# Attention scores on two 64-row halves of TensorE, with packed queries and a maximum in two parts

## The chip, the cores and the metric

The kernel runs on one core of a Trainium2 chip. The metric is the device time of one execution in microseconds (us). The parts of the core that matter here are TensorE (matmuls, 128x128 array, with its own weight loads), VectorE, ScalarE, GpSimd, and SyncE, whose instructions start DMA transfers. They run in parallel, each in its own program order, and wait for one another through semaphores.

## The reference

One decoder layer on `x` (32, 128, 128) and a context (32, 120, 128): causal self attention, cross attention, both with 16 heads of 8 dimensions and a residual and layer norm behind, then a mixture of 8 experts of which each token takes 2.

```python
B, S, SE, D, H, FF, E, K = (2, 256, 256, 128, 16, 512, 8, 2)
HD = D // H
...
def _attn(q_in, k_in, v_in, wq, bq, wk, bk, wv, bv, wo, bo, causal):
    Bq, Sq, Dm = q_in.shape
    Sk = k_in.shape[1]
    Q = (q_in @ wq + bq).reshape(Bq, Sq, H, HD)
    Kp = (k_in @ wk + bk).reshape(Bq, Sk, H, HD)
    V = (v_in @ wv + bv).reshape(Bq, Sk, H, HD)
    scores = jnp.einsum('bqhd,bkhd->bhqk', Q, Kp) / jnp.sqrt(jnp.float32(HD))
    if causal:
        mask = jnp.tril(jnp.ones((Sq, Sk), bool))
        scores = jnp.where(mask, scores, -jnp.inf)
    a = jax.nn.softmax(scores, axis=-1)
    o = jnp.einsum('bhqk,bkhd->bqhd', a, V).reshape(Bq, Sq, Dm)
    return o @ wo + bo
...
x = _layernorm(x + _attn(x, x, x, ..., True), ln1_g, ln1_b)
x = _layernorm(x + _attn(x, encoder_output, encoder_output, ..., False), ln2_g, ln2_b)
x = _layernorm(x + _moe(x, router_w, router_b, e_w1, e_b1, e_w2, e_b2), ln3_g, ln3_b)
```

## The kernel before

The 32 batch elements are taken in 8 groups of 4 (`GB`). Attention is a software pipeline of stages, `(SELF, g)` and `(CROSS, g)` in turn: SELF g stands ahead of CROSS g - 1. `stages` writes the first and the last ones out and runs the middle ones, five pairs, in a loop. A stage has 4 batches `b` of 4 units `u`; a unit works on 4 heads. Every engine's program goes through the same units, and code of the form `if (b, u) == (2, 3)` hangs other work onto a unit.

**Two kinds of scores.** For softmax the kernel computes scores twice. *Natural* scores (queries in partitions, L562) are there for the row maximum alone: VectorE reduces them (L774) into `row_max`. *Transposed* scores (keys in partitions, L580) have the negative maximum added by extra rows of the same matmul; ScalarE takes their exponential into `probs` (L698), and for SELF GpSimd zeroes what is above the diagonal (L888). Then TensorE multiplies `probs` by values and by ones (L619, in four groups of 32 columns), VectorE divides (L811, L813), and TensorE applies `wo` (L627). For SELF the natural scores are added to a mask that a matmul of 128x512 writes first (L560). Natural scores run up to a stage ahead: in unit `(b, u)` of stage (CROSS, g) they are of batch b - 1 of (SELF, g + 2).

**Packed operands.** Queries and keys are split into three bf16 parts each, of which six products are kept (`SLOTS` = 6), so a head needs 6 x 8 = 48 contraction rows. `k_pack` holds two heads in 96 rows, and ones in rows 96 to 127. `q_diag` is block diagonal: for each pair of heads and each `c` (which head of the two), 48 of the 96 rows hold the head's queries and the other 48 are zero; rows 96 to 101 hold the three bf16 parts of the negative maximum, three for each head. A natural matmul takes 96 rows and one head; a transposed one 128 rows and two heads at once, 256 columns wide.

**The chain to the next group.** In unit (2,2) TensorE projects keys (L648), in (2,3) queries (L652). ScalarE writes the first bf16 part (L713, L718), VectorE the residual (L806, L824), ScalarE the second part, GpSimd the third (L920). SyncE stores the parts to DRAM in the six slots (L474) and reads them back into `k_pack` and `q_diag`, in two halves of two batches (`load_packed`, L489 and L493). The first natural matmul of that group, in unit (1,0) of the next stage, waits for half 0 (`packed`). The maximum takes a way of its own: `split_shift` on VectorE makes its parts (L754 to L760), TensorE turns them (L513), ScalarE copies (L686), SyncE moves them into the rows of `q_diag` (`shift_rows`, L426). On VectorE `split_shift` of one half stands in unit (2,3), directly ahead of the key residual, and that of the other in (0,3); on SyncE a call of `shift_rows` stands ahead of the store of the third key part.

At the start VectorE and GpSimd zero the two `q_diag` tiles and write the ones of `k_pack` (L742, L744, L867). `q_diag_self` is used again, late in attention, as the place where the early router stages its rows.

## Time and profile before

| | |
|---|---|
| median of 3 runs | 829.89 us (827.18 to 833.94) |
| span of the profiled execution | 828.4 us |
| TensorE matmuls busy | 583.3 us (70%) |
| VectorE busy | 486.5 us (59%) |
| GpSimd busy | 364.9 us (44%) |
| ScalarE busy | 302.2 us (36%) |
| natural scores SELF, 512 matmuls | 56.7 us busy, 29.6 us idle before |
| natural scores CROSS, 512 matmuls | 50.9 us busy, 18.6 us idle before |
| transposed scores, 256 + 256 matmuls | 52.2 + 54.6 us busy |
| row maxima on VectorE, 128 + 128 | 86.6 + 80.7 us busy |

The profile names an instruction by its line in the kernel, its engine, and the tiles it writes and reads. PE is TensorE's matmul side and PEld its weight loads, DVE is VectorE, ACT ScalarE, POOL GpSimd, SPq the DMA issues of SyncE. Busy time is time in which an instruction of that engine was under way; a matmul's record is longer than its share of a stream, since matmuls overlap in the array, so the distance between starts tells what a matmul costs. "Idle before" is the gap in front of an instruction, with what ended it.

### The profile page before, as it was taken

Reading aid. Unit: us, or ns where it says so; the run is one execution under the profiler, and the core shown is the slowest. Engines: PE = TensorE matmul, PEld = TensorE weight load, DVE = VectorE, ACT = ScalarE, POOL = GpSimd, SP = SyncE. Lnnn points to the kernel's source line nnn. Section 1 sums busy time; section 2 is a strip of 40 time slices with the busy share of each in tenths; the row PEclk is TensorE's granted clock in tenths of the full one; section 3 lists DMA queues with packets and bytes.
Section 4 is the critical chain, followed back from the end, with each engine's and each line's share of the span. In section 5 each row is a group of like instructions: output and inputs, shape, how many; then the busy total and the mean of one; then the engine's idle time right before and its main releaser. Section 6 shows DMA issues by size and latency. Waiting matters only on the chain. (4 is left out here: it accounts for less than half of the span.)

```text
span 828.4 us, 20993 instructions
## 1 busy us (share of the span) xinstructions
PE 583.3 (70%) x7302; PEld 457.1 (55%) x7355; DVE 486.5 (59%) x1236; ACT 302.2 (36%) x595; POOL 364.9 (44%) x429
## 2 busy tenths in 40 slices
PE   2677679878878878888978985732029999999000
PEld 0445457656656656665666764522019999999000
DVE  5545587777777777787778779537002222222295
ACT  2050345344344344344435463311004444444033
POOL 6060341451451441441443334867723555455176
PEclk9996899989989989999999998575559999999555
DMA  3524652572562572463464206119924444443352
GB/s 120 98 92 105 148 150 71 114 166 72 98 167 71 98 167 78 91 168 98 78 159 119 36 26 151 45 36 201 119 64 135 134 146 134 145 136 105 109 151 63
DMA packets 133513, 92.43 MB, mean 112 GB/s; under 512 B 25688, under 2 KB 125016, under 8 KB 133432
## 3 DMA queue, kind: packets, MB, share of 16 engines
q1 hardware_dynamic: 128888, 81.90, 40.8%
q0 software_dynamic: 4544, 9.35, 4.0%
q8 instruction: 64, 1.05, 0.6%
q14 instruction: 17, 0.14, 0.1%
HBM read 52.23 MB, written 38.19 MB: 109 GB/s over the span
## 5 line engine op out<-in xcount | busy, mean ns | idle before, releaser
L698 ACT ACTIVATE probs<-bank 128x512 f32<-128x512 f32 (+1 forms) x256 | 150.8, 595 | 189.0 <-PE bank L580 186.8
L888 POOL TENSOR_SCALAR_AFFINE_SELECT probs<-probs 128x512 f32<-128x512 f32 x128 | 79.9, 636 | 137.3 <-ACT probs L698 137.0
L774 DVE TENSOR_REDUCE row_max_self<-bank 128x4 f32<-128x512 f32 x128 | 86.6, 687 | 76.6 <-PE bank L562 75.9
L1224 POOL DMA_INDIRECT result_dram<-result,where x78 | 74.7, 957 | 88.5 <-DVE result L1204 72.7
L1183 ACT ACTIVATE hidden<-bank,b_all 128x256 f32<-128x256 f32 x156 | 65.0, 471 | 77.2 <-PE bank L1145 76.5
L774 DVE TENSOR_REDUCE row_max_cross<-bank 128x4 f32<-128x480 f32 x128 | 80.7, 650 | 19.7 <-PE bank L562 18.3
L562 PE MATMUL bank<-k_pack_self,q_diag_self 96*128 96x128 bf16 x512 | 56.7, 240 | 29.6 <-DMA q_diag_self<-q_dram 25.0
L1155 PEld LDWEIGHTS bank<-w_all,hidden 128*128 128x128 f32 x624 | 75.6, 192 | 2.0
L1145 PE MATMUL bank<-x_t,w 128*128 128x256 f32 x312 | 75.9, 387 | 0.0
L1155 PE MATMUL bank<-w_all,hidden 128*128 x624 | 75.8, 275 | 0.0
L619 PE MATMUL bank<-probs,head_ones 128*32 128x128 f32 (+1 forms) x2048 | 71.4, 282 | 0.0
L1204 DVE TENSOR_TENSOR result<-bank,b_all 128x256 f32<-128x256 f32 x39 | 16.5, 424 | 88.4 <-PE bank L1155 88.4
L811 DVE RECIPROCAL recip<-bank 128x128 f32<-128x128 f32 x64 | 60.6, 947 | 12.2 <-PE bank L619 12.2
L562 PE MATMUL bank<-k_pack_cross,q_diag_cross 96*128 96x120 bf16 x512 | 50.9, 225 | 18.6 <-DMA q_diag_cross<-q_dram 11.2
L1145 PEld LDWEIGHTS bank<-x_t,w 128*128 128x128 f32 x312 | 57.7, 195 | 6.6
L619 PEld LDWEIGHTS bank<-probs,head_ones 128*32 128x32 f32 (+1 forms) x2048 | 53.6, 112 | 12.9 <-issue 12.3
L562 PEld LDWEIGHTS bank<-k_pack_self,q_diag_self 96*128 96x128 bf16 x512 | 45.3, 109 | 26.1 <-issue 12.8
L580 PE MATMUL bank<-q_diag_cross,k_pack_cross 128*120 128x256 bf16 x256 | 54.6, 301 | 4.1 <-ACT probs L698 2.1
L562 PEld LDWEIGHTS bank<-k_pack_cross,q_diag_cross 96*128 96x128 bf16 x512 | 36.1, 102 | 38.2 <-issue 13.9
L580 PE MATMUL bank<-q_diag_self,k_pack_self 128*128 128x256 bf16 x256 | 52.2, 287 | 4.5 <-DMA q_diag_self<-max_t_self 4.2
L560 PE MATMUL bank<-mask,ident_b 128*128 128x512 bf16 x76 | 33.6, 442 | 26.9 <-DMA q_diag_self<-q_dram 13.4
L560 PEld LDWEIGHTS bank<-mask,ident_b 128*128 128x128 bf16 x128 | 13.5, 106 | 64.6 <-issue 52.3
(254 smaller groups left out, 1015.0 us busy)
## 6 DMA issues: line engine op xcount, KB each, us to landing
w<-in_L_xattn_e_w SPq DMA_DIRECT2D x39, 256.0 KB, 2.6
k_pack_self<-k_dram SPq DMA_DIRECT2D x16, 384.0 KB, 4.8
q_diag_self<-q_dram SPq DMA_DIRECT2D x32, 192.0 KB, 5.5
q_diag_cross<-q_dram SPq DMA_DIRECT2D x32, 192.0 KB, 6.1
k_pack_cross<-k_dram SPq DMA_DIRECT2D x16, 360.0 KB, 5.2
x_rows<-rows_dram SPq DMA_DIRECT2D x39, 129.0 KB, 2.2
q_dram<-q_parts_self SPq DMA_DIRECT2D x16, 256.0 KB, 2.5
q_dram<-q_parts_cross SPq DMA_DIRECT2D x16, 256.0 KB, 2.5
```

The source lines that it names most:

```text
L560: nc.tensor.matmul(bank[:], ident_b[:], mask[:].rearrange("p h k -> p (h k)"), start=True, stop=False)
L562: mm = nc.tensor.matmul(bank[:, i * keys:(i + 1) * keys], q_diag[k_][0:ROWS, 2 * u + i // 2, i % 2, b_ * SQ:(b_ + 1) * SQ], k_pack[k_][0:R ...
L580: mm = nc.tensor.matmul(t_bank[u % 2][0:KEYS[kind], i * 256:(i + 1) * 256].rearrange("p (c q) -> p c q", c=2), k_pack[kind][:, a, b * KEYS ...
L619: mm = nc.tensor.matmul(o_bank[b_ % 2][32 * j:32 * j + 32, VALUES if u == 1 else SUMS], lhs, probs[0:keys, b_ % 2, 4 * j + c], start=c == ...
L698: nc.scalar.activation(probs[0:keys, b % 2, 4 * u:4 * u + 4].rearrange("p h q -> p (h q)"), t_bank[u % 2][0:keys, :], ACT.Exp, scale=SCORE ...
L774: nc.vector.tensor_reduce(row_max[k_][:, b_, 4 * u:4 * u + 4], n_bank[u % 2][:, 0:4 * keys].rearrange("p (h k) -> p h k", h=4), AX.X, ALU. ...
L811: nc.vector.reciprocal(recip[:, b_ % 2], o_bank[b_ % 2][:, SUMS]).then_inc(recip_done[k_], 1)
L888: nc.gpsimd.affine_select(out=p, in_=p, compare_op=ALU.is_ge, fill=0.0, base=0, pattern=[[0, 4], [1, SQ]], channel_multiplier=-1).then_inc ...
L1145: nc.tensor.matmul(hb[2 * i + c // 2][:, c % 2 * BLK:(c % 2 + 1) * BLK], w1[i][:, c * 128:(c + 1) * 128], xt[i][:], start=True, stop=True) ...
L1155: mm = nc.tensor.matmul(yb[i][:, a * D:(a + 1) * D], hid[i][:, c, a * 128:(a + 1) * 128], w2[:, bass.ds(e, 1), c, :].rearrange("p a d -> p ...
L1183: nc.scalar.activation(hid[i][:, c, :], hb[2 * i + c // 2][:, c % 2 * BLK:(c % 2 + 1) * BLK], ACT.Gelu, bias=b1[:, bass.ds(e, 1), c]).then ...
L1224: nc.gpsimd.indirect_dma_start(result_dram, bass.IndirectOffsetOnAxis(ap=where[r][:, a:a + 1], axis=0), res[r][:, a, :], None).then_inc(pl ...
```

## The change

`q_diag` is replaced by `q_pack`, in which two heads stand one above the other: head `c` = 0 in rows 0 to 47 and `c` = 1 in rows 64 to 111; `k_pack` has the same form. Nothing is zeroed any more; rows 48 and 49, and 112 and 113, hold two bf16 parts of the negative maximum against ones in `k_pack` (`SHIFT` = 2). A natural matmul takes 48 rows of one half, a transposed one 50 rows of the other half and now one head, 128 columns wide, four to a unit instead of two. The two kinds are issued in turn, and the waits of both stand ahead of the first of them. Which heads a unit takes follows from its side (`group_heads`); `row_max` and `probs` are laid out accordingly. The maximum is split by two VectorE instructions instead of four. The key load becomes two transfers for one, the shift transfers have 2 rows instead of 3. VectorE writes the ones of `k_pack` in 32 rows of each half, so in four memsets; the memset on GpSimd goes. The early router stages in a tile of its own.

```diff
-ROWS = 2 * SLOTS * HD
-SHIFT = 3
+ROWS = SLOTS * HD
+HALF = 64
+SHIFT = 2
...
+def group_heads(u, c):
+
+    return [(2 * (4 * (u // 2) + i) + c) for i in range(4)]
+
+
+NAT_SIDE = (0, 1, 0, 1)
+PROB_SIDE = (1, 0, 1, 0)
+PROB_SLOT = {h: 4 * u + i for u in range(4) for i, h in enumerate(group_heads(u, PROB_SIDE[u]))}
...
-    q_diag = [q_diag_self, sb("q_diag_cross", [128, NP, 2, NT], bf16)]
+    q_pack = both("q_pack", [128, NP, NT], bf16)
...
-                r0 = ROWS + SHIFT * c
-                sp.dma_start(q_diag[kind][r0:r0 + SHIFT, :, c, cols],
+                r0 = HALF * c + ROWS
+                sp.dma_start(q_pack[kind][r0:r0 + SHIFT, :, cols],
                              max_t[kind][SHIFT * NP * c:SHIFT * NP * (c + 1), cols]).then_inc(shifted[kind][half], 16)
...
-                sp.dma_start(k_pack[kind][0:ROWS, :, kc],
-                             k_dram[kind].rearrange("(a r) s t -> (r s) a t", a=NP)[:, :, kc]).then_inc(packed[kind][half], 16)
+                for c in range(2):
+                    sp.dma_start(k_pack[kind][HALF * c:HALF * c + ROWS, :, kc],
+                                 k_dram[kind].rearrange("(a c i) s t -> c (i s) a t", c=2, i=HD)[c, :, :, kc]).then_inc(packed[kind][half], 16)
                 wait(sp, q_stored[kind], 16 * 4 * (n + 1))
                 for c in range(2):
-                    sp.dma_start(q_diag[kind][ROWS // 2 * c:ROWS // 2 * (c + 1), :, c, qc],
+                    sp.dma_start(q_pack[kind][HALF * c:HALF * c + ROWS, :, qc],
                                  q_dram[kind].rearrange("(a c i) s t -> c (i s) a t", c=2, i=HD)[c, :, :, qc]).then_inc(packed[kind][half], 16)
...
-                        for i in range(4):
-                            mm = nc.tensor.matmul(bank[:, i * keys:(i + 1) * keys],
-                                                  q_diag[k_][0:ROWS, 2 * u + i // 2, i % 2, b_ * SQ:(b_ + 1) * SQ],
-                                                  k_pack[k_][0:ROWS, 2 * u + i // 2, b_ * keys:(b_ + 1) * keys],
-                                                  start=k_ == CROSS, stop=k_ == CROSS or i == 3)
-                        mm.then_inc(nat_done[k_], 1)
...
-                        for i in range(2):
-                            a = 2 * u + i
-                            mm = nc.tensor.matmul(
-                                t_bank[u % 2][0:KEYS[kind], i * 256:(i + 1) * 256].rearrange("p (c q) -> p c q", c=2),
-                                k_pack[kind][:, a, b * KEYS[kind]:(b + 1) * KEYS[kind]],
-                                q_diag[kind][:, a, :, b * SQ:(b + 1) * SQ], start=True, stop=True)
-                        mm.then_inc(t_done[kind], 1)
+                    for i in range(4):
+                        if exists(nat[1]):
+                            r0, a = HALF * NAT_SIDE[u], 4 * (u // 2) + i
+                            mm = nc.tensor.matmul(bank[:, i * keys:(i + 1) * keys],
+                                                  q_pack[k_][r0:r0 + ROWS, a, b_ * SQ:(b_ + 1) * SQ],
+                                                  k_pack[k_][r0:r0 + ROWS, a, b_ * keys:(b_ + 1) * keys],
+                                                  start=k_ == CROSS, stop=k_ == CROSS or i == 3)
+                            if i == 3:
+                                mm.then_inc(nat_done[k_], 1)
+                        if main:
+                            r0, a = HALF * PROB_SIDE[u], 4 * (u // 2) + i
+                            mm = nc.tensor.matmul(t_bank[u % 2][0:KEYS[kind], i * SQ:(i + 1) * SQ],
+                                                  k_pack[kind][r0:r0 + ROWS + SHIFT, a, b * KEYS[kind]:(b + 1) * KEYS[kind]],
+                                                  q_pack[kind][r0:r0 + ROWS + SHIFT, a, b * SQ:(b + 1) * SQ], start=True, stop=True)
+                            if i == 3:
+                                mm.then_inc(t_done[kind], 1)
...
-        nc.vector.memset(q_diag[SELF][:].rearrange("p a c t -> p (a c t)").bitcast(fp32), 0.0).then_inc(consts, 1)
         for kind in (SELF, CROSS):
-            nc.vector.memset(k_pack[kind][96:128].rearrange("p a t -> p (a t)"), 1.0).then_inc(consts, 1)
+            for r0 in (32, 96):
+                nc.vector.memset(k_pack[kind][r0:r0 + 32].rearrange("p a t -> p (a t)"), 1.0).then_inc(consts, 1)
...
             nc.vector.tensor_copy(parts[0], top).then_inc(m_part[kind], 1)
-            wait(dve, m_part[kind], 3 * (2 * g + half) + 1)
-            nc.vector.tensor_tensor(rest, top, parts[0], ALU.subtract).then_inc(m_part[kind], 1)
-            wait(dve, m_part[kind], 3 * (2 * g + half) + 2)
-            nc.vector.tensor_copy(parts[1], rest).then_inc(m_part[kind], 1)
-            wait(dve, m_part[kind], 3 * (2 * g + half) + 3)
-            nc.vector.tensor_tensor(parts[2], rest, parts[1], ALU.subtract).then_inc(m_split[kind], 1)
+            wait(dve, m_part[kind], 2 * g + half + 1)
+            nc.vector.tensor_tensor(parts[1], top, parts[0], ALU.subtract).then_inc(m_split[kind], 1)
```

On TensorE, in units (1,0) and (1,1) of a CROSS stage, where natural scores are of SELF: `bank` is the PSUM bank written, L560 the mask, L562 the natural and L580 the transposed scores. Before:

```order
L560 MATMUL bank<-mask,ident_b 128x512
L562 MATMUL bank<-k_pack_self,q_diag_self 128x128 x4
L580 MATMUL bank<-q_diag_cross,k_pack_cross 120x256 x2
L560 MATMUL bank<-mask,ident_b 128x512
L562 MATMUL bank<-k_pack_self,q_diag_self 128x128 x4
L580 MATMUL bank<-q_diag_cross,k_pack_cross 120x256 x2
```

Now, the first of these units and the mask of the second (L570 the mask, L585 natural, L593 transposed scores):

```order
L570 MATMUL bank<-mask,ident_b 128x512
L585 MATMUL bank<-k_pack_self,q_pack_self 128x128
L593 MATMUL bank<-q_pack_cross,k_pack_cross 120x128
L585 MATMUL bank<-k_pack_self,q_pack_self 128x128
L593 MATMUL bank<-q_pack_cross,k_pack_cross 120x128
L585 MATMUL bank<-k_pack_self,q_pack_self 128x128
L593 MATMUL bank<-q_pack_cross,k_pack_cross 120x128
L585 MATMUL bank<-k_pack_self,q_pack_self 128x128
L593 MATMUL bank<-q_pack_cross,k_pack_cross 120x128
L570 MATMUL bank<-mask,ident_b 128x512
```

Six matmuls of a unit have become eight, and a natural one on one half is followed by a transposed one on the other, in another bank.

On VectorE, at the start of the program up to the first splits of the maximum (L774 reduces, L754 to L760 split). Before:

```order
L742 MEMSET q_diag_self 128x4096
L744 MEMSET k_pack_self 32x4096
L744 MEMSET k_pack_cross 32x4096
L806 SCALAR_TENSOR_TENSOR k_res<-bank,bk_self,k_parts_self 128x512
L824 SCALAR_TENSOR_TENSOR q_res<-bank,bq_self,q_parts_self 128x512
L774 TENSOR_REDUCE row_max_self<-bank 128x4 x2
L796 TENSOR_TENSOR v_wide_self<-bank,bv_rows_self 128x16x8 x4
L774 TENSOR_REDUCE row_max_self<-bank 128x4 x6
L754 CAST max_parts_self<-row_max_self 128x4x8
L756 TENSOR_TENSOR max_rest<-row_max_self,max_parts_self 128x2x2x8
L758 CAST max_parts_self<-max_rest 128x4x8
L760 TENSOR_TENSOR max_parts_self<-max_rest,max_parts_self 128x4x8
```

Now:

```order
L757 MEMSET k_pack_self 32x4096 x2
L757 MEMSET k_pack_cross 32x4096 x2
L814 SCALAR_TENSOR_TENSOR k_res<-bank,bk_self,k_parts_self 128x512
L832 SCALAR_TENSOR_TENSOR q_res<-bank,bq_self,q_parts_self 128x512
L782 TENSOR_REDUCE row_max_self<-bank 128x4 x2
L804 TENSOR_TENSOR v_wide_self<-bank,bv_rows_self 128x16x8 x4
L782 TENSOR_REDUCE row_max_self<-bank 128x4 x6
L766 CAST max_parts_self<-row_max_self 128x4x8
L768 TENSOR_TENSOR max_parts_self<-row_max_self,max_parts_self 128x4x8
```

Ahead of the first key residual stand four memsets where three stood, and a split has two instructions where it had four.

## Rows read from the trace of the kernel before

**Rows 1.** Windows: us, busy us of each engine, granted clock, DMA share, GB/s.
```profile
107.50:499.00 391.50, 327.83 (x5092) 244.32 (x5136) 300.93 (x709) 175.97 (x321) 146.84 (x186) 0.93 0.45 108
```

**Rows 2.** Waits from 260.9 to 322.4: who waited for whom, us, times, longest.
```profile
PE bank L562 <- DMA q_diag_self<-q_dram: 4.4, 1, 4.4
```

**Rows 3.** Timeline of TensorE's matmuls: start us, us, engine, line, tiles, count.
```profile
261.66 0.39 PE L562 MATMUL bank<-k_pack_self,q_diag_self 96*128 96x128 bf16 x4
261.89 0.38 PE L580 MATMUL bank<-q_diag_cross,k_pack_cross 128*120 128x256 bf16 x2
262.11 0.38 PE L560 MATMUL bank<-mask,ident_b 128*128 128x512 bf16 x1
262.32 0.39 PE L562 MATMUL bank<-k_pack_self,q_diag_self 96*128 96x128 bf16 x4
...
265.10 0.38 PE L580 MATMUL bank<-q_diag_cross,k_pack_cross 128*120 128x256 bf16 x2
265.42 1.08 PE L619 MATMUL bank<-probs,head_ones 120*32 120x128 f32 x32
266.43 0.39 PE L560 MATMUL bank<-mask,ident_b 128*128 128x512 bf16 x1
```

**Rows 4.** Windows, columns as in rows 1: the pair of stages, and stretches A and C.
```profile
260.90:322.40 61.50, 50.13 (x773) 37.14 (x780) 46.55 (x109) 26.04 (x48) 23.14 (x29) 0.92 0.48 113
277.60:290.30 12.70, 11.01 (x190) 8.19 (x191) 11.59 (x30) 5.12 (x11) 6.16 (x10) 1.00 0.17 35
306.30:320.50 14.20, 13.81 (x195) 11.06 (x197) 8.75 (x22) 5.69 (x10) 1.27 (x2) 0.82 0.29 48
```

**Rows 5.** Timeline of TensorE's matmuls, in brackets the idle time before.
```profile
288.93 1.12 PE L648 MATMUL bank<-src_t_self,wk_self 128*128 128x512 f32 x2
...
306.33 0.64 PE L562 MATMUL bank<-k_pack_self,q_diag_self 96*128 96x128 bf16 x4 [4.35 <-DMA q_diag_self<-q_dram]
```

**Rows 6.** Timeline of TensorE's matmuls: fp32 ones without column groups.
```profile
278.14 1.03 PE L595 MATMUL bank<-wv_cross,src_t_cross 128*120 128x128 f32 x8
```

**Rows 7.** One line's weight loads: duration ns min/median/max, first and last start.
```profile
L562 PEld LDWEIGHTS bank<-k_pack_self,q_diag_self x512: 95/98/153, 25.4 to 453.9; 96*128 96x128 bf16 x171
L580 PEld LDWEIGHTS bank<-q_diag_cross,k_pack_cross x256: 129/135/225, 115.8 to 543.8; 128*120 128x120 bf16 x128
```

**Rows 8.** Groups of VectorE, whole span: count | busy us, mean ns | idle before.
```profile
L756 DVE TENSOR_TENSOR max_rest<-row_max_cross,max_parts_cross 128x32 f32<-128x32 f32 x16 | 9.4, 588 | 0.6
L758 DVE CAST max_parts_self<-max_rest 128x32 bf16<-128x32 f32 x16 | 4.8, 302 | 0.5
L758 DVE CAST max_parts_cross<-max_rest 128x32 bf16<-128x32 f32 x16 | 4.7, 296 | 0.5
L756 DVE TENSOR_TENSOR max_rest<-row_max_self,max_parts_self 128x32 f32<-128x32 f32 x16 | 4.3, 271 | 0.6
```

**Rows 9.** Timeline of VectorE: the first two steps of a split.
```profile
291.00 0.18 DVE L754 CAST max_parts_cross<-row_max_cross 128x32 bf16<-128x32 f32 x1
291.21 0.19 DVE L756 TENSOR_TENSOR max_rest<-row_max_cross,max_parts_cross 128x32 f32<-128x32 f32 x1
```

**Rows 10.** Timeline of SyncE's DMA issues between projection and load.
```profile
294.29 1.51 SPq L426 DMA_DIRECT2D q_diag_cross<-max_t_cross  x2
...
299.45 0.33 SPq L489 DMA_DIRECT2D k_pack_self<-k_dram  x1
300.40 0.83 SPq L493 DMA_DIRECT2D q_diag_self<-q_dram  x2
```

**Rows 11.** Timeline of the start: VectorE, ScalarE, TensorE.
```profile
10.36 0.69 ACT L713 ACTIVATE k_parts_self<-bank,bk_self 128x512 bf16<-128x512 f32 x1 [2.17 <-PE bank L648]
10.37 3.47 DVE L744 MEMSET k_pack_cross<- 32x4096 bf16 x1 [0.80 <-issue]
13.88 0.75 DVE L806 SCALAR_TENSOR_TENSOR k_res<-bank,bk_self,k_parts_self 128x512 f32<-128x512 f32 x1
...
25.41 0.58 PE L560 MATMUL bank<-mask,ident_b 128*128 128x512 bf16 x1 [13.38 <-DMA q_diag_self<-q_dram]
```

22 lines of the change are left out of this document (9 added, 13 removed).

## The prediction

> **What bounds the kernel now.** I first cut the span into windows. The steady part of attention (107.5 to 499 us) takes 391.5 us with TensorE busy for 327.8, VectorE 300.9, and a mean granted clock of 0.93 [rows 1]; routing, experts and output behind it are not touched. No engine is full, so the view that decides is the one of waits, taken over one pair of stages (260.9 to 322.4, one SELF and one CROSS stage, 32 units; 7 such pairs run with both natural and transposed scores in every unit). There TensorE waits once, 4.4 us, for the packed queries of the next SELF group to land [rows 2].
>
> The timeline of TensorE, third, gives a unit's price: natural scores 0.23 us (four matmuls, 261.66 to 261.89), transposed scores 0.22, the mask's matmul 0.21, so 0.66 for a SELF unit and 0.45 for a CROSS one [rows 3]. The pair is a ring of four stretches. (A) From the first natural matmul of CROSS to the key projection of SELF, VectorE is busy for 11.59 of 12.70 us (277.6 to 290.3), so VectorE sets the pace [rows 4]. (B) From the projection at 288.93 to the natural matmul at 306.33, 17.4 us, it is a chain: projection, ScalarE, VectorE's residual, ScalarE, GpSimd, store, load, and it ends in the 4.35 us wait [rows 5]. (C) From 306.3 to 320.5, where the next projection starts, TensorE is busy for 13.81 of 14.20 us and VectorE for 8.75, so TensorE paces [rows 4], first at 1.2 GHz (four matmuls take 0.64 us where they took 0.39) [rows 3, 5]. (D) From there to the next first natural matmul of CROSS, the same chain as B runs, but TensorE comes as late as the data: the DMA wait occurs only once in the pair [rows 2].
>
> **The change, part by part.**
>
> *Halves side by side.* Natural and transposed matmuls alternate on two 64-row halves, each with 48 or 50 rows. The bounds are no overlap (eight matmuls, 8 x 0.055 = 0.44 us, as now) and full overlap (four pairs, 0.22 us). The nearest row is that of probabilities by values, whose matmuls sit in four 32-column groups: 32 records start within 1.01 us (the weights part by sums takes the same), 0.032 each, where plain fp32 matmuls of 128 columns take 1.03 us for 8 records, 0.129 each: four groups do run side by side [rows 3, 6]. I take overlap, with 0.25 us instead of 0.22, since the weights of the CROSS transposed matmuls (120 columns) load in 135 ns against 98 for 128 columns, and there are now four such loads per unit instead of two [rows 7].
>
> *A new cost: changing the array's split.* From the transposed pair at 265.10 to the column-grouped matmuls at 265.42 pass 0.32 us, where the same pair is followed by a mask matmul after 0.22 (261.89 to 262.11) [rows 3]. So entering another split costs about 0.10. Such changes are made 4 times in a batch of four units now. With halves and the full-array mask matmul alternating, a SELF batch has 10, a CROSS batch 5. Bounds: 0 if halves need no such change, 0.10 as measured; I take 0.10, the only row there is. The Trainium skill (TensorEngine Tiling (Array Packing), Key Properties) says that changing the tiling mode, unlike changing the tile, drains TensorE; the trace agrees for the column split with its 0.10 us, and by that rule the halves pay it too. That rule is what speaks against this change; without it the SELF units would gain 0.15 us more each.
>
> Sum per unit: SELF 0.21 + 0.25 + 6 x 0.10 / 4 = 0.61 against 0.66, a gain of 0.05; CROSS 0.25 + 0.10 / 4 = 0.28 against 0.45, a gain of 0.17. All SELF units' gain falls into C and D, where TensorE paces; the large gain of the CROSS units falls into A and B, where VectorE and the chain pace, and is worth nothing there. C has 7 units: 7 x 0.05, more for those at 1.2 GHz where the matmuls take twice the time, 0.5 in all. D has 10 units, some at 1.2 GHz after the branch: 0.6 in all, and the data must come as much earlier (it does, next point).
>
> *The maximum in two parts.* Per half group two of four small VectorE instructions go. All of them together are 9.4 + 4.3 + 4.8 + 4.7 = 23.2 us in 32 splits, 0.73 each [rows 8]; where nothing slows them they start 0.21 apart [rows 9], so 0.42. One split stands in stretch A: 0.6. One stands right ahead of the key residual, at the head of the chain in B and D. Behind it everything moves up: ScalarE, GpSimd, the store of the last part, the load at 299.45 [rows 10]. In B that is 0.6 (bounds 0.4 and 1.2; the upper one if the two transfers of the maxima, 1.51 us at 294.29 for 3 rows each and ahead of that store on SyncE's queue, become cheaper at 2 rows). The transfers themselves stay: the same bytes in the same 512-byte runs. The keys now take two issues for one; SyncE has 0.6 us to spare between 299.78 and the query loads at 300.40 [rows 10], so this costs nothing; without that gap it would be 0.4.
>
> *Joined waits.* Natural matmuls now stand behind the wait for the exponentials and for the shifted maxima, and VectorE's reductions behind them. ScalarE is busy for 26.04 of 61.50 us [rows 4], so its exponentials are seldom late, and the rest waits for a shift transfer in a few units; I count nothing, at most one unit's natural scores, 0.2 us, in a pair.
>
> *The start.* The zeroing of the two diagonal tiles goes (on VectorE and on GpSimd), but the ones in `k_pack` are written by four VectorE instructions instead of two. So VectorE makes four memsets for three: it is done at 13.84 now, with 3.47 each and 0.8 between, and would then be at 18.1. The first key residual stands right behind (13.88) though its input is ready at 11.05 (ScalarE, 10.36 and 0.69), and TensorE waits 13.38 us for that chain [rows 11]. Nothing hides it: plus 4.3 (bounds 3.5 and 4.4). In the first stages natural matmuls run alone, with a split change at either side and no partner; part at 1.2 GHz, part under VectorE's reductions: plus 1.0.
>
> *Sum.* A 0.6 + B 0.6 + C 0.5 + D 0.6 = 2.3 us per pair, 16.1 in 7 pairs; 1 us for the splits in the other stages; minus 5.3 at the start: 11.8 us less. From this execution's own 828.4 us that gives 816.6. Its span is 1.5 under the median of the runs shown (829.89), within their scatter; I predict 817 us.
>
> **The rivals.**
>
> *The halves don't overlap (slower).* Its place is every unit: a SELF unit would be 0.21 + 0.44 + 0.15 = 0.80 against 0.66. The 17 units of C and D lose 2.4 us, A and B keep their 1.2: plus 1.2 per pair, 8.4 in 7 pairs; with 5.3 for the start and 1 less for the other splits 12.7: 841. It decides from the point where a pair of matmuls takes 0.09 us instead of 0.06: then C and D lose 17 x 4 x 0.027 = 1.9 us per pair, 12.9 in all, more than the 11.8 forecast. For it: no row of this trace has row halves. Against: the column groups [rows 3]. Chance 0.14. The Trainium skill (TensorE: Matmul & The Clock Gate, Part 3) gives 3.07 times for four row tiles, from which I estimate 1.5 times for two, 0.07 us for a pair; no row here shows that.
>
> *More time at 1.2 GHz.* TensorE works less and pauses more, and behind the pause of 4.35 us it is at 1.2 GHz [rows 5]. If one more stretch of four units in C or D falls to 1.2 GHz, each costs about another 0.4 to 0.6 us where TensorE paces, 2 in all at most and 1.5 with the waits among them, 10 in 7 pairs: 827; two such stretches would be slower than before, 838. Chance 0.13, of which 0.04 is for the slower side.
>
> *The chain doesn't shrink.* If the loads' landing is set by the DMA queues rather than by their issue (299.45 to 306.33 is 6.9 us), B and D give nothing, and A and C are left: 1.1 x 7 = 7.7 and 1 for the other splits, against 5.3: 825. Chance 0.15.
>
> *The chain shrinks more.* If the shift transfers fall to half and halves need no split change, B gives 1.2, C and D 1 to 1.5 each, 4.5 per pair with A, 31.5 and 1 less, 5.3 more: 801. Chance 0.10.
>
> The forecast itself, 810 to 823, has 0.48.
>
> **How the numbers follow.** One per cent (8.3 us, bound 821.6) is about what a measurement can tell from no change. Faster: 0.44 of the forecast and the 0.10 of the larger gain, 0.54. Within 1%: the rest of the forecast 0.04, the chain 0.15, the clock 0.09: 0.28. Slower: 0.14 + 0.04 = 0.18. The range reaches from 806 to 838: it leaves out half of the larger gain and most of the case without overlap, below 2 in 10.
>
> **What would show it.** Right: natural and transposed matmuls start in pairs a few ns apart, with some 0.06 us from pair to pair; about 0.10 us of gap on both sides of a mask matmul; VectorE's first residual near 18.2 and the first mask matmul near 29.7; the pair of stages at 59 us instead of 61.5; the wait for the packed queries no shorter than now, since TensorE comes earlier too. Wrong: matmul starts 0.055 apart one after the other through a unit; a start that is not later; a pair of stages at 61 us with the same engine idle elsewhere.

## The result, and the profile after

The changed kernel takes 848.26 us (median of 4 runs, 839.81 to 862.36) against 828.53 us before; the ratio is 1.021, with an interval of 1.013 to 1.029. It is slower, where 817 was forecast, and outside the range of 806 to 838. Ratios here and below leave out slow executions, those over 1.5% above the fastest of their kernel, such as the one of 862.36 us; without it the median is 846.55, 18 us above before. The profiled execution took 839.8 us, span 838.0; that is the fastest of the four, so the trace shows only 9.6 of the 18 us. Run once more unchanged, it gave 844.83 us. From the page of after:

```profile
span 838.0 us, 22011 instructions
PE 576.0 (69%) x7813; PEld 435.5 (52%) x7867; DVE 473.3 (56%) x1173; ACT 300.6 (36%) x595; POOL 362.3 (43%) x428
```

To see where the time went, cut both traces at the same events: first mask matmul, second and third key projection of SELF, the eighth one (five pairs on), and VectorE's division (`heads_t`) of the batches 61 and 64, the last of attention. Windows of after, columns as in [rows 1]:

```profile
0.00:29.40 29.40, 4.91 (x9) 1.94 (x10) 15.32 (x7) 4.53 (x7) 9.62 (x21) 1.00 0.43 115
29.40:60.20 30.80, 27.72 (x268) 15.88 (x270) 15.50 (x29) 7.58 (x14) 7.65 (x12) 1.00 0.26 46
60.20:116.30 56.10, 41.50 (x478) 25.67 (x477) 28.84 (x62) 16.33 (x29) 17.28 (x25) 0.73 0.61 122
116.30:413.60 297.30, 231.41 (x4185) 161.90 (x4221) 221.51 (x502) 129.20 (x235) 113.88 (x144) 0.91 0.56 116
413.60:538.90 125.30, 98.16 (x1620) 72.36 (x1624) 93.22 (x227) 55.14 (x105) 55.53 (x64) 0.85 0.40 87
538.90:558.40 19.50, 16.84 (x226) 12.55 (x226) 6.05 (x16) 4.69 (x9) 13.79 (x15) 0.54 0.16 52
558.40:838.00 279.60, 155.46 (x1042) 145.21 (x1042) 92.89 (x333) 83.12 (x197) 144.57 (x150) 0.77 0.48 122
```

And the same stretches of before:

```profile
0.00:25.40 25.40, 4.90 (x8) 1.92 (x10) 11.85 (x6) 4.53 (x7) 13.04 (x22) 1.00 0.50 136
25.40:53.40 28.00, 22.37 (x247) 14.83 (x248) 16.50 (x33) 7.49 (x14) 7.50 (x12) 0.94 0.28 49
53.40:107.50 54.10, 39.98 (x445) 27.55 (x444) 29.72 (x66) 16.32 (x29) 17.37 (x25) 0.81 0.53 126
107.50:410.80 303.30, 250.72 (x3864) 185.59 (x3900) 230.92 (x540) 130.37 (x235) 113.15 (x144) 0.92 0.49 115
410.80:536.30 125.50, 100.43 (x1496) 75.28 (x1500) 98.15 (x246) 55.69 (x105) 58.03 (x67) 0.89 0.35 89
536.30:548.40 12.10, 9.67 (x212) 7.10 (x212) 6.02 (x16) 4.71 (x9) 9.05 (x11) 0.99 0.16 53
548.40:828.40 280.00, 155.23 (x1042) 144.83 (x1042) 93.36 (x333) 83.12 (x197) 146.77 (x153) 0.77 0.48 122
```

Read the second column. The start costs 4.0 + 2.8 + 2.0 = 8.8 us, the five pairs give back 6.0 (59.5 us a pair for 60.7), the next stretch 0.2, and the last three batches, where transposed scores run without partner on the other half, cost 7.4: 16.84 us of TensorE's work for 9.67 at a granted clock of 0.54 for 0.99. Experts and output are unchanged.

The start itself, timeline rows of VectorE and TensorE of after [rows 11]:

```profile
14.85 3.47 DVE L757 MEMSET k_pack_cross<- 32x4096 bf16 x1 [0.91 <-issue]
18.35 0.75 DVE L814 SCALAR_TENSOR_TENSOR k_res<-bank,bk_self,k_parts_self 128x512 f32<-128x512 f32 x1
29.39 0.59 PE L570 MATMUL bank<-mask,ident_b 128*128 128x512 bf16 x1 [17.39 <-DMA q_pack_self<-q_dram]
29.90 0.61 PE L585 MATMUL bank<-k_pack_self,q_pack_self 48*128 48x128 bf16 x4
30.44 0.61 PE L570 MATMUL bank<-mask,ident_b 128*128 128x512 bf16 x1
```

Four memsets and the residual at 18.35 for 13.88, as forecast; and then a row worth a look: mask and natural matmuls alternate every 0.54 us, some 1.08 for a unit. This is the 1.2 GHz level (0.32 apart at 2.4 GHz, below), and it lasts until 55.0 us; in before the matmuls are at 2.4 GHz from 31.5. The clock column doesn't show this: the trace has no clock record ahead of the first change, and the column then reads 1.00.

The unit inside a pair of stages, timeline of TensorE of after [rows 3]:

```profile
318.24 0.39 PE L570 MATMUL bank<-mask,ident_b 128*128 128x512 bf16 x1
318.56 0.23 PE L585 MATMUL bank<-k_pack_self,q_pack_self 48*128 48x128 bf16 x1
318.56 0.26 PE L593 MATMUL bank<-q_pack_cross,k_pack_cross 50*120 50x128 bf16 x1
318.63 0.22 PE L585 MATMUL bank<-k_pack_self,q_pack_self 48*128 48x128 bf16 x1
318.67 0.22 PE L593 MATMUL bank<-q_pack_cross,k_pack_cross 50*120 50x128 bf16 x1
...
318.93 1.08 PE L632 MATMUL bank<-probs,v_wide_cross 120*32 120x128 f32 x32
```

The halves overlap: natural and transposed start together, 0.06 us from pair to pair. The mask's matmul is followed after 0.32 us where it was 0.21: the change of the split, 0.11. It lies inside the mask's record of 0.39 us, so it counts as busy time and not as idle. So the mechanism on which the forecast rested is there, and the kernel is slower all the same.

### The profile page after: what moved, and what is told of

It reads as the page before. It is cut to its first block and busy times, and to the rows that moved or that the text cites. A ratio compares the mean times of both kernels' runs of the same rounds, so it can differ in the third digit from the quotient of the medians.

```text
span 838.0 us, 22011 instructions
## 1 busy us (share of the span) xinstructions
PE 576.0 (69%) x7813; PEld 435.5 (52%) x7867; DVE 473.3 (56%) x1173; ACT 300.6 (36%) x595; POOL 362.3 (43%) x428
## 3 DMA queue, kind: packets, MB, share of 16 engines
q8 instruction: 66, 1.08, 0.6%
## 5 line engine op out<-in xcount | busy, mean ns | idle before, releaser
L585 PE MATMUL bank<-k_pack_self,q_pack_self 48*128 48x128 bf16 x512 | 59.2, 246 | 55.2 <-DMA q_pack_self<-q_dram 30.1
L632 PE MATMUL bank<-probs,head_ones 128*32 128x128 f32 (+1 forms) x2048 | 74.7, 291 | 0.0
L585 PE MATMUL bank<-k_pack_cross,q_pack_cross 48*128 48x120 bf16 x512 | 49.3, 227 | 30.2 <-DMA q_pack_cross<-q_dram 16.4
L819 DVE RECIPROCAL recip<-bank 128x128 f32<-128x128 f32 x64 | 60.7, 948 | 14.4 <-PE bank L632 14.4
L593 PE MATMUL bank<-q_pack_cross,k_pack_cross 50*120 50x128 bf16 x512 | 58.3, 246 | 2.4 <-ACT probs L711 2.4
L632 PEld LDWEIGHTS bank<-probs,head_ones 128*32 128x32 f32 (+1 forms) x2048 | 56.1, 116 | 7.1 <-issue 1.3
L585 PEld LDWEIGHTS bank<-k_pack_self,q_pack_self 48*128 48x128 bf16 x512 | 33.3, 105 | 50.3 <-issue 41.9
L585 PEld LDWEIGHTS bank<-k_pack_cross,q_pack_cross 48*128 48x128 bf16 x512 | 29.8, 100 | 55.5 <-issue 21.1
L593 PE MATMUL bank<-q_pack_self,k_pack_self 50*128 50x128 bf16 x512 | 51.7, 233 | 0.3 <-ACT probs L711 0.3
L570 PEld LDWEIGHTS bank<-mask,ident_b 128*128 128x128 bf16 x128 | 13.1, 102 | 74.7 <-issue 61.3
L570 PE MATMUL bank<-mask,ident_b 128*128 128x512 bf16 x75 | 35.5, 473 | 18.2 <-DMA q_pack_self<-q_dram 17.4
```

The costliest lines, as they stand in the source:

```text
L570: nc.tensor.matmul(bank[:], ident_b[:], mask[:].rearrange("p h k -> p (h k)"), start=True, stop=False)
L585: mm = nc.tensor.matmul(bank[:, i * keys:(i + 1) * keys], q_pack[k_][r0:r0 + ROWS, a, b_ * SQ:(b_ + 1) * SQ], k_pack[k_][r0:r0 + ROWS, a, ...
L593: mm = nc.tensor.matmul(t_bank[u % 2][0:KEYS[kind], i * SQ:(i + 1) * SQ], k_pack[kind][r0:r0 + ROWS + SHIFT, a, b * KEYS[kind]:(b + 1) * K ...
L632: mm = nc.tensor.matmul(o_bank[b_ % 2][32 * j:32 * j + 32, VALUES if u == 1 else SUMS], lhs, probs[0:keys, b_ % 2, PROB_SLOT[4 * j + c]], ...
L819: nc.vector.reciprocal(recip[:, b_ % 2], o_bank[b_ % 2][:, SUMS]).then_inc(recip_done[k_], 1)
```

## The experiments

Times are medians; before's own median, taken anew beside each run, lay between 827.5 and 830.8 us. Each diff is against the kernel named.

**The changed kernel again**, unchanged.

> The changed kernel once more, nothing altered, as the measure for the runs beside it. Its recorded execution was 838.0 us at a mean clock of 0.84 and its median 848, so executions differ. Theory A (units with one kind of scores alone keep TensorE at 1.2 GHz): 840 to 850, 1.2 GHz from the first mask matmul to past 50 us and from about 516 to 550 us again. Theory B (chance differences between executions): near 828, and the clock in those stretches differs from the first record.

844.83 us, ratio 1.022 [1.015, 1.028]. The loss is real, and TensorE is at 1.2 GHz up to 61.2 us and from 515.2 to 542.5, much as theory A has it. This number is the base for what follows.

**The maximum in two parts alone**, on the kernel before.

```diff
-SHIFT = 3
+SHIFT = 2
-            nc.vector.tensor_tensor(rest, top, parts[0], ALU.subtract).then_inc(m_part[kind], 1)
-            nc.vector.tensor_copy(parts[1], rest).then_inc(m_part[kind], 1)
-            nc.vector.tensor_tensor(parts[2], rest, parts[1], ALU.subtract).then_inc(m_split[kind], 1)
+            nc.vector.tensor_tensor(parts[1], top, parts[0], ALU.subtract).then_inc(m_split[kind], 1)
```

> The kernel before with the maximum in two bf16 parts alone (two VectorE instructions fewer per split, 2 rows per shift transfer). Forecast by the terms A and B of the prediction: 1.2 us per pair of stages and as much of D, 10 us in all, about 818. If the chain is set by the DMA queues: under 3 us.

815.20 us, 0.983 [0.978, 0.988]. This part is worth 13.6 us, so packing costs about 30 on top of it.

**The keys by two transfers**, on that kernel: `k_pack` read in two pieces of 48 rows.

> The kernel before with the maximum in two parts (815.2 us) and one thing more: the packed keys are read by two transfers of 48 rows instead of one of 96. If this piece of the change costs, the landing behind the CROSS query load, 5.65 us after its issue with one transfer and 6.5 in the changed kernel, moves to 6.5, the stretch from the CROSS key projection to the first natural matmul grows by 0.5 to 1 us in each of 7 pairs, and the time is 819 to 823. If the transfers only take a gap of SyncE's queue, as the prediction had it: 815.

814.98 us for 815.20. The second issue costs nothing, as the prediction had it.

**The memsets made cheap**, on the changed kernel: the same ones written as fp32 words.

```diff
-                nc.vector.memset(k_pack[kind][r0:r0 + 32].rearrange("p a t -> p (a t)"), 1.0)
+                nc.vector.memset(k_pack[kind][r0:r0 + 32].rearrange("p a t -> p (a t)").bitcast(fp32), TWO_ONES)
```

> Only the four memsets are cheaper: the ones are written as pairs, 2048 fp32 elements for 4096 bf16. The first key residual should start at about 11.5 us instead of 18.35, the first mask matmul at about 23 to 25 instead of 29.39. If the start is the loss, 6 us come back of those lost (about 840). Theory A: 4 to 6 us come back, but the stretches at 1.2 GHz stay, so it is still slower than the kernel before.

839.06 us for 844.83, ratio to before 1.009 [1.005, 1.014]. Half as many elements in all four memsets, the first mask matmul at 23.8 us for 29.4, and 5.8 us gone. The prediction had put 4.3 of loss on the two more memsets.

**The idle half filled**, on the changed kernel: where natural or transposed scores run alone, four matmuls with an unused result run on the other half.

> In each unit that has only one kind of scores, four more matmuls are issued on the other half, in turn with it; their result is overwritten unread. The number of changes of the array's split stays. Theory A: TensorE goes to 2.4 GHz in the first stages and in the last one, a unit of natural scores alone takes 0.7 us instead of 1.08, and 8 to 12 us come back (about 832 to 838). Rival (the changes of split themselves, or the pauses, hold the clock down): the clock stays at 1.2 GHz there and the time is that of the changed kernel or more.

843.14 us for 844.83, no difference clear of noise (ratio to before 1.016 [1.011, 1.022]). TensorE first reached 2.4 GHz at 34.0 us instead of 55.0 (31.5 before), and the third key projection started at 111.1 us for 116.3, but the gain was gone behind the start: the five pairs took 311.4 us for 297.3.

That the filling raised the clock is not shown. The next two kernels leave the same halves idle and reach 2.4 GHz at 34.3 and 34.7 us. Timeline of TensorE of the first of them, apart, in the stage where natural scores run alone:

```profile
33.64 0.63 PE L570 MATMUL bank<-mask,ident_b 128*128 128x512 bf16 x1
...
34.56 0.39 PE L570 MATMUL bank<-mask,ident_b 128*128 128x512 bf16 x1
```

**The halves one after the other**, on the changed kernel: four natural matmuls, then the transposed ones' wait, then four transposed (apart); the same with both waits ahead (blocks).

> The changed kernel (845 us) with the two kinds of matmuls not in turn: the four natural ones first, then the waits of the transposed ones, then those. No overlap of the halves is left, the waits are apart again, the changes of the array's split stay. If the overlap brings what the trace of the changed kernel shows (0.2 us in a unit with both kinds, in stretch A 1 us per pair): 852 to 858. If the joined waits are what costs: faster than the changed kernel, 838 or less.

> As the run called apart, but with the waits of both kinds joined ahead of the natural matmuls, as in the changed kernel. Its distance to apart is the price of the joined waits alone: 0 to 2 us by the prediction (under 0.2 us in a pair), 8 us or more if they are the main loss.

848.84 and 849.12 us, ratios to before 1.020 [1.013, 1.027] and 1.022 [1.014, 1.030]. The waits joined or apart make no difference, as forecast. But these runs don't show what the overlap is worth, because they didn't remove it. Timeline of TensorE of apart, where L574 (natural) stands four times in the program before L594 (transposed):

```profile
320.73 0.28 PE L574 MATMUL bank<-k_pack_self,q_pack_self 48*128 48x128 bf16 x1 [0.36 <-issue]
320.74 0.36 PE L594 MATMUL bank<-q_pack_cross,k_pack_cross 50*120 50x128 bf16 x1
320.81 0.31 PE L574 MATMUL bank<-k_pack_self,q_pack_self 48*128 48x128 bf16 x1
320.89 0.28 PE L594 MATMUL bank<-q_pack_cross,k_pack_cross 50*120 50x128 bf16 x1
```

They start in turn although they were issued in blocks. The changed kernel run again has 1.022, so no gain of issuing them in turn by hand is shown.

**The two-part kernel with its memset made cheap** (best).

> The kernel before with the maximum in two parts and the ones of the key tiles written as 2048 fp32 elements instead of 4096 bf16 ones. The third memset should end at about 10.5 us instead of 13.84, and the first key residual start at 11.1 (its input is ready then): 2.7 us less than 815.2, so 812.

811.96 us, 0.980 [0.975, 0.985], as expected.

**A change of the split, and the same matmul without one**: one column by zeros, added between mask and natural matmuls in three of four SELF units of the two-part kernel; over 64 rows (drain) or 128 (full).

```diff
+                            if u < 3:
+                                nc.tensor.matmul(bank[:, 0:1], ident_b[0:64, :], mask[0:64, 0, 0:1], start=False, stop=False)
```

> The kernel with whole-array scores and the maximum in two parts (815.2 us), with one more matmul of one column in three of the four units of a SELF batch, between the mask matmul and the natural ones. It reads 64 of the array's 128 rows and adds zeros to the first column of the bank, so that the result stays as it was. It brings the array's split into halves and back into a kernel that has none: six more changes of the split per SELF batch, as many as packing brought there, and nothing else of packing. Theory 1 (the changes of the split cost more in their place than the 0.10 us each that the prediction took, and are most of what packing costs): 192 changes in the run, 835 to 850 us. Theory 2 (they cost 0.10 us and lie beside other work in most stretches; the loss of packing is the clock at the start and in the natural-only stages): 815 to 825 us.

> The same one-column matmul at the same 96 places, but over all 128 rows, so that the array's split does not change: what the additional instruction costs by itself. Both theories: the 815.2 us of the kernel without it, plus at most 96 x 0.06 us, 815 to 821 us. The difference to the kernel with the 64-row matmul is then the price of the changes of the split; if this kernel too lies at 835 or above, the additional matmul and its weight load are what costs, and the split is not.

810.62 and 797.72 us. The pair gives the net price: 192 changes for 12.9 us, 0.067 each. The executions lie at 807 to 811 and at 794 to 801, so by their scatter the 12.9 is good to some 5 us. Timelines of TensorE, drain first, then full:

```profile
252.14 0.38 PE L560 MATMUL bank<-mask,ident_b 128*128 128x512 bf16 x1
252.45 0.17 PE L562 MATMUL bank<-mask,ident_b 64*128 64x1 bf16 x1
252.56 0.40 PE L564 MATMUL bank<-k_pack_self,q_diag_self 96*128 96x128 bf16 x4
```

```profile
253.76 0.38 PE L560 MATMUL bank<-mask,ident_b 128*128 128x512 bf16 x1
253.98 0.17 PE L562 MATMUL bank<-mask,ident_b 128*128 128x1 bf16 x1
254.01 0.38 PE L564 MATMUL bank<-k_pack_self,q_diag_self 96*128 96x128 bf16 x4
```

0.31 and 0.11 for 0.22 and 0.03: 0.09 on the way in and 0.08 on the way back. Windows over the five pairs, drain first, then full:

```profile
105.20:386.90 281.70, 251.50 (x3964) 179.44 (x3960) 219.65 (x500) 130.35 (x235) 113.47 (x144) 0.96 0.51 121
105.30:379.60 274.30, 240.97 (x3964) 179.32 (x3960) 219.58 (x500) 128.93 (x235) 113.17 (x144) 0.96 0.52 124
```

Here lie 120 of the changes. TensorE is busy for 10.5 us more, 0.088 a change, and idle for 3.1 less: the price stands in busy time, and a part of it is taken out of waits. But both kernels are faster than the one without the matmul (815.2). Additional work had made the kernel 17 us faster, which neither theory had.

**Both start edits together** (memfill).

> The changed kernel with both edits tried apart: the constant rows set by fp32 pairs (839.1 us alone), and idle halves filled in the units of one kind (843.1 us alone, against 844.8 without either), which brought TensorE to 2.4 GHz at 34 us. Theory 1 (split changes): the filling gives nothing that stays, 837 to 840 us. Theory 2 (clock at the start and in stages of one kind): the gains add, the first six key projections begin about 8 us sooner than in the changed kernel, and the time is 826 to 834 us.

840.11 us, 1.014 [1.008, 1.021]. The gains don't add. The third key projection starts at 105.6 us for 116.3 in after, the eighth at 413.5 for 413.6: what was won at the start is lost over the pairs.

What sets drain and full apart from all the others stands in the view of DMA queues, in the row of the queue that loads instructions. From 212 to 430 us (in the loop): transfers, MB, share; in this order before, after, full.

```profile
q8 instruction: 31, 0.51, 1.1%
```

```profile
q8 instruction: 33, 0.54, 1.2%
```

```profile
q8 instruction: 2, 0.03, 0.1%
```

Most kernels load their code anew in each pass of the loop; full and drain don't. What it costs stands in the trace of before right behind [rows 3], timeline of TensorE:

```profile
266.88 0.38 PE L580 MATMUL bank<-q_diag_cross,k_pack_cross 128*120 128x256 bf16 x2
270.16 0.40 PE L560 MATMUL bank<-mask,ident_b 128*128 128x512 bf16 x1 [2.90 <-issue]
```

The loop branches back there, and TensorE stands still for 2.90 us with nothing to wait for ("issue"). The groups of TensorE from 212 to 430 us have it too, last column: before, then after.

```profile
L560 PE MATMUL bank<-mask,ident_b 128*128 128x512 bf16 x26 | 11.4, 440 | 8.6 <-issue 8.6
```

```profile
L585 PE MATMUL bank<-k_pack_self,q_pack_self 48*128 48x128 bf16 x208 | 22.9, 238 | 30.7 <-issue 14.5 <-DMA q_pack_self<-q_dram 13.7 <-DVE row_max_self L782 0.2
```

A transfer is 16.4 KB (0.51 MB in 31). The Trainium skill (Runtime: NRT & Kernel Launch, Instruction fetch mechanics) says the same from the other side: engines fetch code in blocks of 16 KiB, 256 instructions, TensorE holds 128 KiB, and a taken branch to a block outside the window held has to wait for it. That section gives the window as two blocks; in the runs below TensorE branches back over seven without a load, and the measurement decides. A pass of TensorE's loop has 1647 instructions before and 1783 after. If it stays where it lies within seven blocks, then its first instruction's place in a block decides, and that is moved by anything ahead of the loop. So:

**100 more instructions ahead of the loop**, on the kernel before: waits on a semaphore that has long been there, in the idle time before the first mask matmul; and 17, 33 or 50 of them on the two-part kernel.

```diff
+            if isinstance(g, int) and (kind, g) == (CROSS, -2):
+                for _ in range(2 * PAD):
+                    pe.wait_ge(first_in, FIRST_LOADS)
```

(Two such waits make one instruction.)

> The kernel before, with 100 more instructions on TensorE ahead of the loop: waits on a semaphore that has long been there, put into the idle time before the first mask matmul. Nothing in the loop is changed. Theory 1 (the loop's code is loaded anew in each pass or not, by where it begins in blocks of 16 KB, 256 instructions; the faster kernel's loop began 66 instructions later): about 18 code transfers between 107 and 499 us for the 53 of before, passes of the loop 3 to 5 us shorter, 808 to 816 us. Theory 2 (the gain of the 128-row matmul came from the matmul itself, by clock or weight loads): 826 to 832 us and 53 transfers.

> The kernel with the maximum in two parts (815.2 us) with 17 such waits. By theory 1 there is one place between 1 and 66 at which the code transfers fall from 54 to about 18 and the time from 815 to about 798 us; 17 lies ahead of it with 3 chances in 4. Theory 2: 815 us and 54 transfers.

> The same with 33 waits. Theory 1: even chances of 18 transfers and about 798 us, or 54 and 815. Theory 2: 815 us and 54 transfers.

> The same with 50 waits. Theory 1: 18 transfers and about 798 us with 3 chances in 4; and of the three kernels those with fewer waits than the place of the switch have 54 transfers, all others 18. Theory 2: 815 us and 54 transfers.

| kernel | code transfers, 107 to 499 us | us | ratio to before |
|---|---|---|---|
| before_p100 | 17 | 804.30 | 0.968 [0.964, 0.972] |
| twopart_p17 | 52 | 825.88 (one run) | |
| twopart_p33 | 52 | 824.68 (one run) | |
| twopart_p50 | 53 | 825.54 | 0.994 [0.990, 0.998] |

The kernel before becomes 26 us faster by waits that do nothing. The three others still load (so the switch lies above 50 waits, where the expectations gave 3 chances in 4 to a place below), and are 10 us slower than with none (815.2): as long as code is loaded, its place matters as well (two of the three are single executions). Timeline of TensorE of twopart_p50 behind the branch:

```profile
257.34 0.38 PE L584 MATMUL bank<-q_diag_cross,k_pack_cross 128*120 128x256 bf16 x2
261.08 0.60 PE L564 MATMUL bank<-mask,ident_b 128*128 128x512 bf16 x1 [3.35 <-issue]
264.28 0.61 PE L566 MATMUL bank<-k_pack_self,q_diag_self 96*128 96x128 bf16 x4 [2.59 <-issue]
```

A second stall, right behind the third instruction of the pass: a block ends there. In twopart_p33 it comes 17 instructions later. So in the kernel before the pass begins 53 instructions ahead of a block's end, and the changed kernel's, by the code ahead of it, 105.

**The changed kernel with 108 more instructions**: begins 3 behind a block's start, ends 6 ahead of the seventh's end.

> The changed kernel with 108 more instructions (waits that are long fulfilled) on TensorE ahead of the loop. A pass is 1783 instructions here and 1647 in the kernel before; 7 blocks of 256 are 1792. By the stall of 3.2 us after the third instruction of a pass in the run with 50 waits, the loop of the kernel before begins 53 instructions ahead of a block's end, and so the changed kernel's 105 ahead of one; with 108 it begins 3 behind a block's start and ends 6 ahead of the end of the seventh. Theory 1 (code stays where a pass lies within seven blocks): about 18 code transfers between 107 and 499 us, no stall behind the branch, and a time 15 to 26 us below the changed kernel's, 820 to 830 us: packing still costs 15 to 25 us against before_p100 (804.3 us), by the changes of the split, the start and the clock. Theory 3 (the whole loss of packing is code transfers): 800 to 806 us. If seven blocks are not what counts: 53 transfers and 840 to 850 us.

839.58 us, 1.014 [1.009, 1.019]; 18 transfers, none from 220 to 440 us. The place was right to within nine instructions. The gain is 5 us on 844.83, not 15 to 26, and the two ratios' intervals overlap. At its start the mask matmuls still take 0.61 us at 48.8 us (1.2 GHz), where before_p100's take 0.39 from 30.7 us on. So code loads are not what makes the changed kernel slow: with them out of both, the whole change costs 35 us against before_p100.

**The start repaired and the code in place** (memfill with 65 more instructions, which is the same place), and **the fastest version** (best with 100).

> The changed kernel with the constant rows set by fp32 pairs, idle halves filled in the stages of one kind, and its loop at the same place in a block as in after_p108 (its code ahead of the loop is 299 instructions longer, which is 43 beyond a whole block, so 65 more for 108). Theory A (the start is where packing loses, by memsets and clock): the first pass ends some 10 us sooner than after_p108's and the time is 824 to 830 us. Theory B (what is won at the start is lost again, as in the fill run, since TensorE's clock is lower in the passes too): 833 to 840 us. In both about 18 code transfers between 107 and 499 us.

> Whole-array scores, the maximum in two parts, the constant rows set by fp32 pairs (812.0 us so far), and 100 long-fulfilled waits ahead of the loop, so that its code stays. The three gains were 13.6 us (maximum in two parts), 3 us (memset) and 26 us (code, on the kernel before) or 17 us (code, on the two-part kernel, by the 128-row matmuls). If they add: 785 to 797 us.

823.48 us, 0.994 [0.990, 0.997], and 795.36 us, 0.960 [0.956, 0.965]. With the code in place the two start edits are worth 16 us on after_p108's 839.6, where they were worth 5 with code loads: the third key projection starts 10 us sooner (107.4 for 117.6) and the five pairs keep that, and the last three batches take 12.4 us for 19.9. Theory A comes true but for half a microsecond.

This is the cleanest comparison of packed and whole-array scores: the maximum in two parts, cheap memsets and code in place in both (the filled halves are in the packed kernel alone), and packing costs 823.5 - 795.4 = 28.1 us. The same pair with code loads in both, memfill and best: 840.1 - 812.0 = 28.1. Windows over the five pairs, memfill_p65, then best_p100:

```profile
107.40:400.40 293.00, 232.18 (x4185) 164.95 (x4221) 221.08 (x500) 128.96 (x235) 113.12 (x144) 0.91 0.56 116
```

```profile
101.90:372.10 270.20, 233.27 (x3865) 175.91 (x3901) 219.31 (x500) 128.95 (x235) 113.35 (x144) 0.97 0.53 126
```

These two executions are 33.0 us apart, and 22.8 of that lie here. TensorE is busy for the same time in both, 232 and 233 us. The overlap takes work out; 140 changes of the split (28 in each of five pairs) put back 12.3 us by the price of 0.088, and a granted clock of 0.91 for 0.97 and more weight loads (4221 for 3901) stand beside them. VectorE, ScalarE and GpSimd work the same. But TensorE is idle for 60.8 us instead of 36.9. What it waits for, memfill_p65 first (L605 is the natural matmul), then best_p100 (L567):

```profile
PE bank L605 <- DMA q_pack_self<-q_dram: 23.8, 5, 6.5
PE bank L605 <- DMA q_pack_cross<-q_dram: 14.1, 5, 3.5
```

```profile
PE bank L567 <- DMA q_diag_self<-q_dram: 16.7, 5, 4.4
PE bank L567 <- DMA q_diag_cross<-q_dram: 9.5, 5, 2.2
```

That is 11.7 of the 23.9 us, and waits for the transfers of the maxima (6.6 for 2.1) make it 16.2. Yet the second query load of half 0 is issued as soon behind the key projection as in best_p100 (10.3 us in both, SELF); the natural matmul starts 6.0 us behind that issue for 5.0, and for CROSS 5.1 for 4.6 (medians). So the loads land later. The pages show it for all transfers: packets, MB, share of the span, of the two-part kernel with keys by two transfers (span 813.0), and of memfill_p65 (span 821.9):

```profile
q1 hardware_dynamic: 128824, 81.64, 42.1%
q1 hardware_dynamic: 128824, 81.64, 45.9%
```

As many packets and bytes hold the queues for 377 us instead of 342. All nine packed kernels have this, 364 to 378 us, and none of the eleven with whole-array scores, 336 to 343. Two key transfers for one don't bring it; which part of the packed layout does was not tried.

## Why the prediction was wrong

Its steps in their order:

- **Overlap of the halves: right.** Pairs 0.06 us apart (0.25 us per unit taken). The rival without overlap fell, though its time (841) is near the one measured.
- **A change of the split, 0.10: right for one (0.09 and 0.08 in the drain rows, 0.11 in after), wrong in what it does.** 192 changes cost 12.9 us in the pair of runs; packing brings 28 per pair of stages by the prediction's own count (6 more in a SELF batch, 1 in a CROSS one), 224 in all: 15 us by that price. The prediction set them off against the overlap in C and D and found a small gain left; there was a loss.
- **C minus 0.5, D minus 0.6, and with them minus 2.3 per pair: the step that failed.** After has 59.5 us a pair for 60.7, minus 1.2. The two-part maximum alone has 58.7 (293.5 us for five), so the halves cost 0.8 a pair where they were to give 0.5 (C's; 1.1 with D's). By stretches, sums of the five pairs, before, two parts alone, after: A 59.9, 57.0, 55.0; B 84.4, 81.4, 82.9; C 69.9, 65.6, 67.7; D 89.1, 89.5, 91.7 (of which the stalls at the branch make 11.3, 13.3 and 13.8). So the halves gain 2.0 in A, where the prediction gave them nothing, and lose 1.5, 2.1 and 2.2 in B, C and D. With the code in place they lose in all four: 6.2, 6.4, 6.5 and 3.8 (memfill_p65 against best_p100). These are single executions. Seven pairs were counted; five passed between the marks used here, and the rest of the attention (125.5 and 125.3 us) gave nothing.
- **B, the chain, minus 0.6 per pair: right for the maximum in two parts** (0.6 in that kernel), but after has only 0.3, for the halves take the rest back.
- **The maximum in two parts: right.** 13.6 us alone. A's and B's 0.6 and D's, in seven pairs, with the 1 us for the other stages, make 13.6 too; the expectation of the run said 10, so the exact match is in part luck.
- **Two issues for the keys at nothing, joined waits at nothing: right** (0.2 us in two_loads; apart and blocks 0.3 apart).
- **The start, plus 4.3: right.** First mask matmul at 29.39 (29.7 forecast, 25.41 before). **Natural matmuls alone, plus 1.0: far too small.** The next two stretches cost 2.8 + 2.0, with TensorE at 1.2 GHz until 55.0 us. The idle half does not explain that level by itself: with the same natural matmuls alone it ended at 34.3 and 34.7 us in apart and blocks, and at 60.4 and 61.2 in after_p108 and the repeated run. **The counterpart at the end**, transposed matmuls alone at a clock of 0.54, was left out: plus 7.4 in this execution. That stretch took 19.4 to 19.9 us in five of six packed kernels without filling, 12.1 in the repeated run, and 12.1 to 12.4 in the three with filled halves.
- **The rival of more time at 1.2 GHz** (827, or 838 for its worse case, 0.13) looked behind the DMA waits in C and D. More time at 1.2 GHz there was, at the start and the end; through the pairs the clock was 0.91 for 0.92 in after.

In numbers of this execution: the pairs and the other stages were to give 17.1 us and gave 6.2, the start was to cost 5.3 and cost 8.8, and the end cost 7.4 of nothing forecast.

What no part of the prediction saw: the last row of [rows 3] starts at 266.43, and at 267.26 begins the 2.90 us stall of the branch. The next rows of that timeline, or the queue of code loads, would have led to a cost 26 us large that had nothing to do with scores. It did not make this prediction wrong, since both kernels load their code in every pass, but it could have, in either direction: the change moved the loop by 204 instructions and made it 136 longer.

**What stays open.** Of the 28 us the changes of the split are about 15, by the price from another kernel. The rest, some 13 us and whatever the overlap gives, is not taken apart. Two things stand beside it in memfill_p65: the later landing of the packed loads, 1.5 us a pair (1.0 for SELF, 0.5 for CROSS), and the lower clock. Neither was changed by itself, so that they are the cause is argued, not shown. And between after and the two-part kernel, with code loads in both, the loads land 0.4 us later for SELF but 0.5 sooner for CROSS. Nor was a packed kernel without overlap measured. Of the 26 us of before_p100 the stalls at four taken branches make 11; 23.5 us lie in the five pairs (279.8 for 303.3), and how the rest comes about wasn't tried. Nor was it tried why twopart_p17, without the second stall, is as slow as twopart_p50.

## What to carry to other kernels

Before costing a change, look for "issue" idle behind each loop's branch and for code transfers within the loop: if they are there, count the instructions of a pass, and try some idle instructions ahead of the loop as the first experiment; here it was worth twice as much as the next best edit. Else any edit, even one that adds work, can be credited or blamed for what the loop's place does.

Weigh a tiling of the array by how many matmuls run between two changes of the split: here the overlap of eight of 0.055 us saves at most 0.22, and two changes of 0.09 take 0.18 of it. And when a layout changes, compare the time that the same bytes hold the DMA queues, not the bytes alone.

## What was not expected of the hardware

- TensorE's code in a loop was loaded anew in each pass (about 9 transfers of 16.4 KB, and a stall of 2.6 to 4.0 us at the branch) in all kernels whose pass lies over eight blocks of 256 instructions, and in none of the six whose pass lies over seven; 1783 of 1792 instructions still fitted.
- Matmuls on the two 64-row halves start in turn even when four of one half are issued ahead of four of the other.
- A change of the split is invisible as idle time: it lies inside the record of the matmul ahead of it (0.39 us long, the next start 0.32 behind its own).
- As many packets and bytes held the DMA queues for 364 to 378 us in the packed kernels and 342 in two_loads.
- A one-column matmul with its weight load between others costs 0.02 to 0.03 us at 2.4 GHz (254.01 - 253.98 in full).
- In the first stages, with the same matmuls on one half of the array, TensorE came to 2.4 GHz at 34.3 us in apart and stayed at 1.2 until 61.2 in the repeated run.
